# Gates stored as [column, row] in each set of four rows, triangle operands written in runs of four rows

**Profile.** One profiled execution on the slowest core, in us unless ns is written; L12 is line 12 of the kernel. 1 busy time (PEld: TensorE's weight loads), 2 busy tenths in 40 slices (PEclk: granted clock), 3 DMA queues, 4 the chain that ended last, 5 costly groups with the idle time before them and its releaser, 6 DMA issues.

```text
span 323.4 us, 5716 instructions
## 1 busy us (share of the span) xinstructions
PE 260.7 (81%) x1862; PEld 207.5 (64%) x1862; DVE 265.9 (82%) x594; ACT 184.3 (57%) x330; POOL 206.1 (64%) x253
## 2 busy tenths in 40 slices
PE   2889788899967987778899377979769977889980
PEld 1768554599955774445899277954258844459870
DVE  1589988969999899999999985368986988887993
ACT  2508888668433387866664253135453868859430
POOL 1322689998394407995995960089944078997096
PEclk9979999999997999999999859999996999999995
DMA  7400000000000000000000000000000000000024
GB/s 245 189 0 3 1 2 0 3 0 2 0 1 2 0 0 2 0 3 0 2 1 2 0 0 0 2 2 0 0 2 0 0 3 0 2 0 2 1 99 162
DMA packets 2761, 5.93 MB, mean 18 GB/s; under 512 B 304, under 2 KB 432, under 8 KB 2736
## 3 DMA queue, kind: packets, MB, share of 16 engines
q1 hardware_dynamic: 2448, 4.93, 4.2%
q10 hardware_dynamic: 288, 0.68, 0.7%
HBM read 3.51 MB, written 2.10 MB: 17 GB/s over the span
## 4 chain that ended last, share of the span: by engine, by line
DVE 37%; PE 24%; POOL 17%; ACT 9%; issue 8%; DMA 2%; POOLq 1%; ACTq 1%; DVEq 0%; SPq 0%
DVE ab L738 4%; DVE strip_raw L720 4%; DVE part_sums L784 4%; ACT gates L513 4%; PE ps L951 4%; POOL ab L412 3%; PE ps L939 3%; PE ps L1006 3%; PE ps L1129 2%; DVE sums L699 2%; DVE stats L654 2%; PE ps L1046 2%; POOL strip_raw L452 2%; POOL centred L267 2%; DMA x<-x_grid 2%
## 5 line engine op out<-in xcount | busy, mean ns | idle before, releaser
L1006 PE MATMUL ps<-w_high,square 128*128 128x320 f16 x192 | 53.9, 300 | 12.9 <-DVE ab L738 11.2
L513 ACT ACTIVATE gates<-ps,undo 128x384 f32<-128x384 f32 x96 | 52.8, 582 | 17.8 <-PE ps L1007 17.1
L738 DVE TENSOR_TENSOR ab<-ps,gates 128x256 f32<-128x256 f32 x96 | 52.5, 601 | 8.9 <-ACT gates L513 8.3
L1007 PE MATMUL ps<-w_low,square 128*128 128x320 f16 x192 | 53.6, 299 | 0.0
L412 POOL TENSOR_TENSOR ab<-gates,rstd x22 | 28.1, 1308 | 18.5 <-DVEq L820 18.5
L1006 PEld LDWEIGHTS ps<-w_high,square 128*128 128x128 f16 x192 | 18.6, 97 | 31.1 <-DVE ab L738 19.4
L939 PE MATMUL ps<-params,x 128*128 128x128 f32 x96 | 20.1, 375 | 16.0 <-POOL x L417 5.0
L399 POOL TENSOR_TENSOR gate_const<-gates,c_out 128x512 f32<-128x512 f32 x22 | 30.4, 1380 | 2.7
L400 POOL TENSOR_TENSOR x<-x,gate_const 128x512 f32<-128x512 f32 x22 | 29.1, 1323 | 1.7
L951 PE MATMUL ps<-params 128*128 128x256 f32 x104 | 30.0, 435 | 0.0
L939 PEld LDWEIGHTS ps<-params,x 128*128 128x128 f32 x96 | 15.8, 194 | 19.5 <-DVE x L843 6.6
(11 more groups left out here) (162 smaller groups left out, 659.2 us busy)
## 6 DMA issues: line engine op xcount, KB each, us to landing
x<-x_grid SPq DMA_DIRECT2D x8, 256.0 KB, 6.4
x_new_grid<-x SPq DMA_DIRECT2D x8, 256.0 KB, 2.2
params<-params_dram SPq DMA_DIRECT2D x1, 713.0 KB, 7.8
params<-params_dram ACTq DMA_DIRECT2D x1, 598.5 KB, 6.2
params<-params_dram ACTq DMA_DIRECT2D x1, 64.0 KB, 4.0
```

The costliest lines, as they stand in the source:

```text
L513: act.activation(dst, src[:, :, :, 0:GATES], ACT.Sigmoid, scale=undo[n][:, 0:1]).then_inc(s["gated"], 1)
L738: dve.tensor_tensor(dst, lin, gate, ALU.mult).then_inc(s["operands"], 1)
L1006: pe.matmul(out, rows, w_high[:, :], start=True, stop=False)
L1007: last = pe.matmul(out, rows, w_low[:, :], start=False, stop=True)
```

**Starting point.**

| | before |
|---|---|
| time, median of 3 runs | 326.11 us |
| profiled execution: its time / its span | 325.32 us / 323.4 us |
| TensorE busy | 260.7 us (81%) |
| VectorE (DVE) busy | 265.9 us (82%) |
| ScalarE (ACT) busy | 184.3 us (57%) |
| GpSimd (POOL) busy | 206.1 us (64%) |
| mean granted TensorE clock | 0.952 |

**Reference program.**

```python
h = layernorm(z)                                  # over the 32 channels of a position
p = einsum('bijd,ed->bije', h, wp)                # 64 columns: a and b
g = sigmoid(einsum('bijd,ed->bije', h, wg))       # 64 columns
a, b = split(p * g, 2)                            # the operands
t = einsum('bikd,bjkd->bijd', a, b)               # the triangle product, per channel
out = einsum('bijd,ed->bije', layernorm(t), w_out)
gate = sigmoid(einsum('bijd,ed->bije', h, w_gate))  # 32 columns
x = x + out * gate
```

**Change tried.** In each set of four rows the gates are stored as [column, row] instead of [row, column]. ScalarE writes them in this order and reads PSUM with the column outermost, bank and row of the bank within. VectorE's operand multiply walks in the same order, so that it writes four adjacent rows of a channel, then the next channel. The readers of the output gates (`gate_out`, and the loop on GpSimd) take every fourth element of a set.

```diff
@@ -259,8 +259,18 @@
             else:
                 engine.wait_ge(S[n]["stack_kept"], sum(i not in STACK_VECTOR[n] for i in range(g + 1)))
 
+        def gate_set(t):
+
+            return gates[:, t * SET_ROWS * GATES:(t + 1) * SET_ROWS * GATES]
+
         def gate_out(g):
-            return by_row(gates[:, g * RPG * GATES:(g + 1) * RPG * GATES], GATES)[:, :, 2 * CH:GATES]
+
+            sets = gates[:, g * RPG * GATES:(g + 1) * RPG * GATES].rearrange("p (t n r) -> p t r n", r=SET_ROWS, n=GATES)
+            return sets[:, :, :, 2 * CH:GATES]
+
+        def by_set(t):
+
+            return t.rearrange("p (t r c) -> p t r c", r=SET_ROWS, c=CH)
 
         def scale_group(engine, g):
             r = rstd[:, g * RPG:(g + 1) * RPG].unsqueeze(2).to_broadcast([128, RPG, CH])
@@ -391,12 +401,12 @@
                                 mask_operands(pool, g, CH + half * (CH // 2), CH // 2).then_inc(masked, 1)
 
 
-                const = c_out[n][:, :].unsqueeze(1).to_broadcast([128, RPG, CH])
+                const = c_out[n][:, :].unsqueeze(1).unsqueeze(1).to_broadcast([128, SPS, SET_ROWS, CH])
                 for g in range(GROUPS - len(CONST_VECTOR[n])):
                     pool.wait_ge(s["gated"], SPS * (g + 1))
                     if g:
                         pool.wait_ge(s["const_added"], g)
-                    link(pool.tensor_tensor(by_row(gate_const[:, :]), gate_out(g), const, ALU.mult))
+                    link(pool.tensor_tensor(by_set(gate_const[:, :]), gate_out(g), const, ALU.mult))
                     pool.tensor_tensor(group(x, g), group(x, g), gate_const[:, :], ALU.add).then_inc(s["const_added"], 1)
 
                 if n == 0:
@@ -406,10 +416,10 @@
                 pool.wait_ge(rstd_out, TRIANGLES.index(n) + 1)
                 with pool.Fori(GATE_VECTOR[n], GROUPS) as g:
                     gate = gates[:, bass.ds(g * RPG * GATES, RPG * GATES)]
-                    gate = gate.rearrange("p (r n) -> p r n", n=GATES)[:, :, 2 * CH:GATES]
-                    r = rstd[:, bass.ds(g * RPG, RPG)].unsqueeze(2).to_broadcast([128, RPG, CH])
-                    out = group(gate_rstd, g).rearrange("p (r c) -> p r c", c=CH)
-                    pool.tensor_tensor(out, gate, r, ALU.mult).then_inc(s["gate_scaled"], 1)
+                    gate = gate.rearrange("p (t n r) -> p t r n", r=SET_ROWS, n=GATES)[:, :, :, 2 * CH:GATES]
+                    r = rstd[:, bass.ds(g * RPG, RPG)].rearrange("p (t r) -> p t r", r=SET_ROWS)
+                    r = r.unsqueeze(3).to_broadcast([128, SPS, SET_ROWS, CH])
+                    pool.tensor_tensor(by_set(group(gate_rstd, g)), gate, r, ALU.mult).then_inc(s["gate_scaled"], 1)
                 for g in POOL_ADDED:
                     pool.wait_ge(s["out_scaled"], g + 1)
                     if g in CONST_VECTOR[n]:
@@ -507,10 +517,9 @@
                     act.wait_ge(s["projected"], t + 1)
                     if t == 0:
                         act.wait_ge(weights_split, TRIANGLES.index(n) + 1)
-                    src = ps[:, set_bank(t):set_bank(t) + 2, 0:FOLDED].rearrange("p b (r n) -> p b r n", r=2)
-                    dst = gates[:, t * SET_ROWS * GATES:(t + 1) * SET_ROWS * GATES]
-                    dst = dst.rearrange("p (b r n) -> p b r n", b=2, r=2)
-                    act.activation(dst, src[:, :, :, 0:GATES], ACT.Sigmoid, scale=undo[n][:, 0:1]).then_inc(s["gated"], 1)
+                    src = ps[:, set_bank(t):set_bank(t) + 2, 0:FOLDED].rearrange("p b (r n) -> p n b r", r=2)
+                    dst = gate_set(t).rearrange("p (n b r) -> p n b r", b=2, r=2)
+                    act.activation(dst, src[:, 0:GATES, :, :], ACT.Sigmoid, scale=undo[n][:, 0:1]).then_inc(s["gated"], 1)
 
 
                 def keep_stack(g):
@@ -730,11 +739,10 @@
 
                 def operands(t):
                     dve.wait_ge(s["gated"], t + 1)
-                    lin = ps[:, set_bank(t):set_bank(t) + 2, 0:FOLDED].rearrange("p b (r n) -> p b r n", r=2)[:, :, :, GATES:PROJ]
-                    rows = gates[:, t * SET_ROWS * GATES:(t + 1) * SET_ROWS * GATES]
-                    gate = rows.rearrange("p (b r n) -> p b r n", b=2, r=2)[:, :, :, 0:2 * CH]
-                    dst = ab[:, :].rearrange("p (c r) -> p r c", r=SIDE)[:, t * SET_ROWS:(t + 1) * SET_ROWS, :]
-                    dst = dst.rearrange("p (b r) c -> p b r c", b=2)
+                    lin = ps[:, set_bank(t):set_bank(t) + 2, 0:FOLDED].rearrange("p b (r n) -> p n b r", r=2)[:, GATES:PROJ, :, :]
+                    gate = gate_set(t).rearrange("p (n b r) -> p n b r", b=2, r=2)[:, 0:2 * CH, :, :]
+                    dst = ab[:, :].rearrange("p (c r) -> p c r", r=SIDE)[:, :, t * SET_ROWS:(t + 1) * SET_ROWS]
+                    dst = dst.rearrange("p c (b r) -> p c b r", b=2)
                     dve.tensor_tensor(dst, lin, gate, ALU.mult).then_inc(s["operands"], 1)
 
                 position_sums(0)
@@ -769,9 +777,9 @@
                     dve.wait_ge(s["operands"], SETS)
                     mask_operands(dve, GROUPS - 1, 0).then_inc(masked_last, 1)
                 for g in CONST_VECTOR[n]:
-                    const = c_out[n][:, :].unsqueeze(1).to_broadcast([128, RPG, CH])
+                    const = c_out[n][:, :].unsqueeze(1).unsqueeze(1).to_broadcast([128, SPS, SET_ROWS, CH])
                     part = group(centred, g)
-                    link(dve.tensor_tensor(by_row(part), gate_out(g), const, ALU.mult))
+                    link(dve.tensor_tensor(by_set(part), gate_out(g), const, ALU.mult))
                     dve.tensor_tensor(group(x, g), group(x, g), part, ALU.add).then_inc(s["const_added_vector"], 1)
 
 
@@ -819,8 +827,9 @@
                 rsqrt(rstd[:, :], var[:, :], newton[:, :])
                 dve.sem_inc(rstd_out, 1)
                 for g in range(GATE_VECTOR[n]):
-                    r = rstd[:, g * RPG:(g + 1) * RPG].unsqueeze(2).to_broadcast([128, RPG, CH])
-                    link(dve.tensor_tensor(by_row(group(gate_rstd, g)), gate_out(g), r, ALU.mult))
+                    r = rstd[:, g * RPG:(g + 1) * RPG].rearrange("p (t r) -> p t r", r=SET_ROWS)
+                    r = r.unsqueeze(3).to_broadcast([128, SPS, SET_ROWS, CH])
+                    link(dve.tensor_tensor(by_set(group(gate_rstd, g)), gate_out(g), r, ALU.mult))
                 if n == 0:
                     split_weights(1)
 
```

**Predicted.** VectorE was taken as busiest in the projection, gate and product stretches, with GpSimd close to full. 326.1 - 8 (shorter product) + 2 (output gates) = 320 us, range 312 to 331.

**Effect.** Run time went up by 1.4%.

The changed kernel takes 328.39 us (median of 9 runs, 327.75 to 328.94) against 324.73 us for the kernel before in the same comparison (9 runs, 322.9 to 326.45). The ratio is 1.0138, with a 95% interval of 1.0109 to 1.0168: slower by 1.4%. The profiled span went from 323.4 to 326.4 us.

The account below looks back on a forecast made before the run.

Parts of the forecast that it names:

- -8 us for the shorter operand product: Gain expected on the path: about 4 us in the second triangle and 2 us in each of the other two.
- +2 us for the output gates: GpSimd's 22 multiplies by rstd read with a 16-byte hop; even chances of some 0.3 us each, half hidden.
- The operand product: VectorE's multiply by the gates, written in runs of four: about 370 ns instead of 601, 0.23 us less, 96 times.
- the hop on the PSUM source would cost little: The product's PSUM read now hops 640 bytes per element; little cost expected, as ScalarE takes 730 ns for 512 elements hopping.
- The gates on ScalarE: ScalarE's gating of four projected rows at a time was expected to stay near 582 ns.
- the gain on the path: Of 22 us less VectorE work, only 8 us was to count: 4 in the second triangle, 2 in each other.
- the 2 us in the first and third triangle: Gain of 2 us in each, given by the loop of projection, gate and product over three buffers.
- the 4 us in the second: The second triangle could shrink by about 4 us before GpSimd, masking and adding constants, and ScalarE limit it.
- masking as a limit: In the second triangle GpSimd, masking and adding constants, was to limit the gain, with ScalarE, after about 4 us.
- The way to end slower that was named: VectorE's PSUM hop cancels the write's saving, gates take 0.1 us more, GpSimd's multiplies 0.35 us more: 332 us; slower: 0.21.

**Why the prediction was wrong.**

**What decided the outcome.** The new order of the gates makes every reader of the output gates step 16 bytes at each element, and these readers lie on the path. With all these reads put in memory order (the same elements, taken as they lie), and nothing else changed, the kernel took 319.38 us instead of 328.39; that hop is worth 9.0 us, and the rest of the change is a gain of 4.9 us against the 324.3 us of the kernel before in the same comparison.

The forecast was -8 us for the shorter operand product and +2 us for the output gates, -6 us in all. In the profiled executions, 3.0 us apart, the stretches of the operand products gave 3.4 us, the other stretches of the triangles lost 8.8 us, and the convolution, with what else is left, gave 2.4 us. So both terms were wrong, and both in the same direction.

**The step that failed: the price of the hop on the output gates.** The prediction gave GpSimd's reads even chances of 0.3 us on 22 multiplies, half of it hidden, and so put +2 us. The hop did cost 0.27 us in each (1308 to 1576 ns on average), near the size named. The errors were in the weight and in the list. The forecast halved the cost twice, for the even chances and for what would be hidden. But every multiply grew, and hardly any of it was hidden: 22 times 0.27 us is 5.9 us, the three stretches behind the wait for rstd grew by 1.9, 1.8 and 2.0 us, 5.7 us in all, and they went back to their old lengths when the multiplies by rstd alone were put in memory order (323.66 us). And the multiplies of the output gates by the constant, which take the same hop, stood at nothing in the sum, with no reason given. They grew by 0.28 us each (1380 to 1657 ns), and VectorE's two in the second triangle by 0.9 us together, on the path. With them in memory order as well, the profiled span fell by another 3.3 us (320.9 to 317.6 us). Of these, 2.1 us lay in the second triangle between the operands and rstd: 0.9 us in VectorE's two multiplies, and the rest in three small instructions of VectorE that ran beside GpSimd's multiplies. What was left lay in the first and third triangle.

**A sign that was there before.** A row of the kernel before did show what an element hop costs VectorE: 144 elements written with one took 408 ns, and the prediction used it for the write. It was not carried over to the reads in SBUF that the change adds. VectorE's multiply by rstd went from 692 to 1086 ns, 0.77 ns more for each element. The Trainium skill, page Vector Engine (DVE) Microarchitecture Reference, section Measured stream behaviour on trn2, gives 1.054 ns per column for streams in runs of at least two words and 1.73 where one source hops 4 KiB at each element, with 1.71 for such a write; the trace agrees in kind and is near in size (0.68 more there, 0.77 here, with a hop of 16 bytes). For GpSimd the Trainium skill, page GPSIMD Engine Reference, section Performance pitfalls for Q7 kernels, says that a read step over 8 bytes costs about half as much again per element in such kernels; here the whole instruction grew by a fifth (1042 to 1256 ns, 1266 to 1518 ns), and the measurement decides.

**The operand product: right in direction, its size a little off.** About 370 ns were forecast and 418 measured; 0.183 us less instead of 0.23. That the hop on the PSUM source would cost little was not measured by itself. The gates on ScalarE were to stay at 582 ns and did. Neither part of the change alone gives the shorter product: with the product's new order alone it took 599 ns (and the kernel 323.28 us against 324.3), with the new storage alone 624 ns (and the kernel 331.66 us).

**The second step that failed: the gain on the path.** The prediction had -8 us: 4 in the second triangle, 2 in each of the others. The traces have 1.2, 0.6 and 1.6 us, and with all reads in memory order 1.6, 0.6 and 2.0 us. So the 2 us in the first and third triangle were about right once the hop was gone; the 4 us in the second never came. 17.6 us less work on VectorE became 3.4 us, as VectorE then waited for ScalarE's gates (14.3 us idle instead of 8.3). Not even all of the 3.4 us is the shorter product's: with the product back at 624 ns and the new storage kept, the same stretches were only 1.9 us longer. In the second triangle VectorE also waited behind GpSimd's masking: the split of the scaled input into high and low parts grew from 1362 to 1600 ns, and without the masking it took 689 ns in the kernel before. The prediction named masking as a limit, but counted 4 us as free before it. With the masking left out in both kernels, one execution of each, the faster product was worth 1.1 us there, so that even then the 4 us were not to be had: TensorE was busy 21.87 of the 24.20 us. The Trainium skill's page GPSIMD Engine Reference, section Specifications, says that GpSimd shares its SBUF interfaces with VectorE when VectorE's instruction has two SBUF inputs; the split is such an instruction, and the trace agrees, with 689 ns without masking against 1362 ns beside it in the kernel before.

**The way to end slower that was named** had three parts at once. The one on GpSimd's multiplies came true, with 0.27 us for the 0.35 named. The other two did not: the hop on VectorE's PSUM source did not eat up the shorter write (418 ns, not 601), and the gates took no longer. One of the three was enough, together with the multiplies by the constant, which were not named, and a gain of less than half the 8 us.

**What to carry to other kernels.**

A layout that turns a write into runs can turn some reader's runs into hops. List every reader of the tile, on every engine, price each by the step of its innermost dimension, and weigh each by whether its engine is on the path there, before counting what the writer saves. Here the readers that the change was not about cost 9.0 us, and all the rest of the change gave 4.9. If both orders are wanted, the part of the tile with the other readers can be laid out by itself (here the output gates are a third of it); that was not tried, and on ScalarE it may need a second instruction for each set.

**What the runs showed of the hardware beyond that.**

**Hops don't add.** VectorE's product of 256 elements took 418 ns with a hop on the PSUM source only, 601 with a hop on the write only, 599 with hops on both sources, and 624 with hops on the SBUF source and on the write. Beside a hop on the PSUM source, that on the SBUF source costs 181 ns; beside one on the write it costs 23. The hop on the PSUM source was never taken away alone with the write in runs, so its own price stays open.

**TensorE's clock gave something back, and not by the storage alone.** At equal distance from the last mixed product of the second triangle (54 to 62 us behind it), TensorE was granted less clock in the kernel before than in the changed one (the columns are those of the windows above; the granted clock is the third number from the end). The kernel before, in one window of 8 us:

```profile
240.60:248.60 8.00, 7.24 (x27) 6.41 (x28) 5.31 (x19) 1.20 (x2) 2.47 (x3) 0.57 0.00 0
```

The changed kernel, likewise:

```profile
245.10:253.10 8.00, 7.69 (x45) 6.99 (x46) 5.68 (x19) 2.46 (x5) 3.74 (x4) 0.79 0.00 0
```

The kernel before without GpSimd's masking in the second triangle, its gates stored in the old order:

```profile
236.60:244.60 8.00, 7.84 (x46) 7.20 (x47) 5.71 (x19) 2.63 (x5) 3.76 (x4) 0.79 0.00 0
```

In all three TensorE had waited 2.57 us for VectorE just ahead. Then the clock fell from its full level of 2.4 GHz (1.00) to 1.2 GHz (0.50), and stayed there longer in the kernel before: 27 matmuls instead of 45 or 46 in the 8 us. The third triangle's first product came 76.6 us after the second's last mixed product in the kernel before, 74.8 us in the changed one, and 74.6 us in the kernel before without the masking. So these 1.8 us come with the shorter stay at 1.2 GHz, and the new storage isn't needed for it, though every run with the new storage and the masking had 74.8 to 74.9 us. What decides it was not tested. Executions of the unchanged kernel differ by more: one took 321.23 us with a mean granted clock of 0.960, another 325.6 us with 0.953.
